# Attention with a quantized dense layer: the last tile's f product moved behind its sums, and the scaled copy of the sums shared by two engines

### What is the reference?

```python
xn = layernorm(x)                                    # no affine part
q, k, v = xn @ Wq.T, xn @ Wk.T, xn @ Wv.T
attn = softmax(causal(q @ k.T / 32))
w = clip(round(kernel / s), -8, 7) * s               # s = max|kernel| / 7
out = x + attn @ v + xn @ w + bias + (xn @ a) @ b
```

### What does the change do?

In the last own tile (15) the unit `f` now stands behind the last `x` instead of ahead of the first `t`. In every own tile the second half of the scaled copy to `pxn` is made by VectorE instead of ScalarE, at the place of the last `x` in VectorE's list; TensorE waits for both halves.

```diff
     p = NQ - 1
-    yield "f", p, 0
-    yield "f", p, 1
     yield "t", p, 0
     for b in range(n_chunks(p)):
         if b + 1 < n_chunks(p):
             yield "t", p, b + 1
         yield "x", p, b
+    yield "f", p, 0
+    yield "f", p, 1
     yield "pt", p, 0
...
                 if b == 0 and p >= 1:
                     t.wait_ge(a_px, p)
+                    t.wait_ge(v_px, p)
...
                 t.wait_ge(a_px, i + 1)
+                t.wait_ge(v_px, i + 1)
...
                 s.activation(out=pxn[:, 0:512], in_=ps_px[0][:, :], func=AF.Copy,
-                             scale=rinv[i % 2][:, 0:1])
-                s.activation(out=pxn[:, 512:1024], in_=ps_px[1][:, :], func=AF.Copy,
                              scale=rinv[i % 2][:, 0:1]).then_inc(a_px, 1)
...
+            elif kind == "x" and j == n_chunks(i) - 1:
+                v.wait_ge(t_c, idx(i, j) + 1)
+                v.wait_ge(v_rl, i + 1)
+                if pts:
+                    v.wait_ge(t_pt, pts)
+                v.tensor_scalar(out=pxn[:, 512:1024], in0=ps_px[1][:, :],
+                                scalar1=rinv[i % 2][:, 0:1], scalar2=None,
+                                op0=ALU.mult).then_inc(v_px, 1)
             elif kind == "pt":
+                pts += 1
```

More of the change, by code:

```diff
@@ L282, in build_nc @@
     v_xn, v_mx, v_mf, v_dg, v_lw = sem("v_xn"), sem("v_mx"), sem("v_mf"), sem("v_dg"), sem("v_lw")
-    v_lt, v_rl, v_pt = sem("v_lt"), sem("v_rl"), sem("v_pt")
+    v_lt, v_rl, v_pt, v_px = sem("v_lt"), sem("v_rl"), sem("v_pt"), sem("v_px")
     v_o = [sem("v_o0"), sem("v_o1")]
@@ L530, in vector_program @@
     def vector_program(v):
+        pts = 0
         v.memset(epsc[:, :], EPS).then_inc(v_eps, 1)
```

### What did one profiled run look like?

One profiled execution on the slowest core, in us unless ns is written; L12 is line 12 of the kernel. 1 busy time (PEld: TensorE's weight loads), 2 busy tenths in 40 slices (PEclk: granted clock), 3 DMA queues, 4 the chain that ended last, 5 costly groups with the idle time before them and its releaser, 6 DMA issues.

```text
span 598.5 us, 8311 instructions; the slowest of 8 cores (593.4 to 598.5 us)
## 1 busy us (share of the span) xinstructions
PE 497.6 (83%) x2656; PEld 242.6 (41%) x2704; DVE 222.4 (37%) x438; ACT 187.0 (31%) x385; POOL 75.0 (13%) x85
## 2 busy tenths in 40 slices
PE   4993966175456999999999999899989999999994
PEld 1442433142223454444454445344444444544441
DVE  3046328706276631512434353620433132221301
ACT  3014243132344530530232434243242323323130
POOL 7100403000000003210412110200110102010000
PEclk9997898569695999999999999999999999999998
DMA  8984994441000222502222321120100101010000
GB/s 114 150 204 144 294 221 116 14 131 71 1 0 2 71 72 106 177 0 71 106 106 107 106 79 64 71 72 1 70 1 36 37 2 70 1 71 1 6 32 35
DMA packets 15640, 45.33 MB, mean 76 GB/s; under 512 B 1872, under 2 KB 4176, under 8 KB 15600
## 3 DMA queue, kind: packets, MB, share of 16 engines
q0 software_dynamic: 10416, 27.40, 17.6%
q1 hardware_dynamic: 4896, 17.34, 9.9%
q10 hardware_dynamic: 288, 0.07, 0.1%
HBM read 42.83 MB, written 8.39 MB: 86 GB/s over the span
## 4 chain that ended last, share of the span: by engine, by line
PE 73%; DVE 11%; issue 8%; ACT 6%; DMA 1%; DVEq 0%; ACTq 0%; POOL 0%; POOLq 0%
PE bank L416 17%; PE bank L384 17%; PE bank L371 10%; PE bank L443 9%; PE bank L435 7%; PE bank L334 5%; PE bank L349 3%; PE bank L402 2%; ACT xnT L477 2%; DVE negm L577 2%; DVE xn L567 2%; DVE bst L547 2%; DVE weff L650 1%; ACT ptb L505 1%; PE bank L318 1%
## 5 line engine op out<-in xcount | busy, mean ns | idle before, releaser
L416 PE MATMUL bank<-xn,ptb 128*128 128x512 bf16 x527 | 129.2, 384 | 5.7 <-ACT ptb L505 4.6
L384 PE MATMUL bank<-xnT,qT 128*128 128x512 bf16 (+1 forms) x560 | 129.3, 371 | 5.1 <-ACT xnT L477 4.1
L492 ACT ACTIVATE pr<-bank,negm 128x512 bf16<-128x512 f32 (+1 forms) x72 | 47.7, 663 | 217.8 <-DVE negm L577 212.9
L577 DVE TENSOR_REDUCE negm<-bank 128x1 f32<-128x512 f32 (+1 forms) x72 | 47.6, 662 | 155.8 <-PE bank L384 112.1
L384 PEld LDWEIGHTS bank<-xnT,qT 128*128 128x128 bf16 x576 | 55.5, 99 | 61.4 <-issue 7.1
L371 PE MATMUL bank<-xnT,m_sb 128*128 128x512 bf16 x256 | 61.8, 405 | 14.8 <-ACT qT L482 13.5
L416 PEld LDWEIGHTS bank<-xn,ptb 128*128 128x128 bf16 x544 | 50.6, 99 | 56.3 <-issue 9.7
L435 PE MATMUL bank<-weff,xnT 128*128 128x512 bf16 x246 | 58.3, 379 | 2.7 <-ACT qT L482 2.3
L349 PE MATMUL bank<-identb_s,xn 128*128 128x128 bf16 x256 | 23.6, 246 | 44.5 <-DVE xn L567 33.5
L713 POOL DMA_DIRECT2D out<-xr x16 | 9.1, 569 | 349.4 <-DVE xr L621 349.4
L678 POOL TENSOR_TENSOR xr<-xr,biasb_s 128x1024 f32<-128x1024 f32 x16 | 37.8, 2364 | 78.3 <-DMA xr<-xown 78.3
(11 more groups left out here) (63 smaller groups left out, 342.7 us busy)
## 6 DMA issues: line engine op xcount, KB each, us to landing
xs<-xall SPq DMA_DIRECT2D x24, 512.0 KB, 4.5
xr<-xown POOLq DMA_DIRECT2D x16, 512.0 KB, 3.8
out<-xr POOLq DMA_DIRECT2D x16, 512.0 KB, 3.0
xnT<-xall SPq DMA_DIRECT2D x8, 512.0 KB, 9.5
xnT<-wker POOLq DMA_DIRECT2D x6, 512.0 KB, 8.1
xn<-wq POOLq DMA_DIRECT2D x8, 256.0 KB, 12.9
wv_sb<-wvT POOLq DMA_DIRECT2D x2, 1024.0 KB, 28.2
xn<-wk POOLq DMA_DIRECT2D x8, 128.0 KB, 12.8
```

The lines of the kernel that those rows point to most:

```text
L384: mm = t.matmul(ps_s[n % 2][:, 0:w], qT[:, cc * 512 + (p % 4) * 128:cc * 512 + (p % 4 + 1) * 128], tokens_T[:, b, cc, 0:w], start=(cc == 0 ...
L416: mm = t.matmul(ps_px[h][:, :], ptb[n % 2][:, k * 128:(k + 1) * 128], xn[:, L * C + h * 512:L * C + (h + 1) * 512], start=(L == 0), stop=( ...
L492: s.activation(out=pr[n % 8][:, 0:w], in_=ps_s[n % 2][:, 0:w], func=AF.Exp, bias=negm[p % 2][:, b:b + 1], scale=1.0, accum_out=lsum[p % 2] ...
L577: v.reduce_max(negm[p % 2][:, b:b + 1], ps_s[n % 2][:, 0:w], axis=AX.X, negate=True).then_inc(v_mx, 1)
```

### What were the times without the change?

| What | Value |
|---|---|
| time, median of 3 runs | 600.88 us (599.41 to 602.19) |
| span of the profiled execution, slowest core | 598.5 us (cores 593.4 to 598.5) |
| TensorE busy | 497.6 us, 83% of the span |
| VectorE busy | 222.4 us, 37% |
| ScalarE busy | 187.0 us, 31% |
| GpSimd busy | 75.0 us, 13% |
| chain that ended last | TensorE 73%, VectorE 11%, issue 8%, ScalarE 6% |
| VectorE's addition out of a 128x512 bank (L621), mean | 692 ns |

### What did the forecast say?

The prediction took TensorE to set the time at the end and VectorE's unbroken work to bound the stretch around 90 us. It summed -1.6 + 2.3 + 0.7 = +1.4 us to 602.3 us, range 598.8 to 605.5.

### What happened to the run time?

Change in run time: +0.55%.

The change made the kernel slower: 604.84 us median (603.81 to 607.95) against 600.93 us (599.41 to 603.54) of the kernel before, timed beside it; ratio 1.0055, 95% interval 1.003 to 1.008. In the profiled executions the spans of the cores went from 593.4 to 598.5 us to 599.7 to 603.7 us.

A forecast was written before the change was run, and what follows sets the result against it.

The forecast's parts named there:

- the delay of the early LayerNorm: Around 90 us, VectorE's copies for tiles 0 and 1 were to delay the LayerNorm that TensorE awaits by 2.3 us.
- A credit: Tile 2's 4.49 us diagonal would probably shrink and give back some of the early delay; no separate size given.
- The end: In the last tile, f behind the sums covers TensorE's wait for both scaled copies, taking 1.6 us off.
- Tile 3's copy: In the next stretch that VectorE bounds, this copy was to add perhaps 0.7 us.
- Later tiles: Before the end, odd tiles get diagonals later, even ones slightly earlier: about nothing in sum.
- the way to slower that the prediction named: Odd tiles' later diagonals hold up pxt, some 0.5 us in five tiles, with full early delay: about 605.5 us; slower 0.24.
- The halving of the copy: At the end, sharing the scaled copy with VectorE was to add nothing, since f covers it anyway.

### Why the prediction held only by its range

The prediction put 602.3 us, 1.4 us more than before, and gave "within 0.5%" the best chance. Measured were 604.84 us against 600.93 us, a ratio of 1.0055 (1.003 to 1.008): slower by a little over half a per cent. The time lies in the range of 598.8 to 605.5 us, close to its upper end, and the direction of the sum was right. One term of the sum was far too small, and that the time still lies in the range is partly luck: with that delay as it was measured on six of the eight cores, up to 8.0 us in place of 2.3 us, the sum is 608 us, beyond the range.

**Main cause: VectorE, which takes its operations strictly in order, stands until the last sums of tiles 0 and 1 are ready.** The change gave it half of the scaled copy of each tile's sums, and behind those places in its list are the maxima of the quantizing and the LayerNorm that TensorE needs next. From tile 0's scaled copy to that LayerNorm took 15.7 us on six of eight cores before and 23.3 to 23.7 us on all of them after. With f moved and the sharing left out of tiles 0 to 3 it was back at 15.7 us on five cores (on the other three GpSimd's bias additions held VectorE up), and that kernel was faster than the one before (ratio 0.9951, 0.9917 to 0.9984) although tiles 4 to 15 still shared. With tile 1 alone sharing, and f in its old place, the stretch was 21.07 us (median of the cores) and the ratio 1.0107 (1.0049 to 1.0165).

**The step that failed: the delay of the early LayerNorm was sized at 2.3 us and is 7.6 to 8.0 us on six cores, 4.8 and 3.7 us on the two others.** Two errors made it.

- *Tile 1's wait was left out.* For tile 0 the prediction let VectorE wait and copy, 2.9 us; compared on core 4, that place moves tile 1's diagonal (VectorE's next product in the list) by 2.17 us. For tile 1 it spoke of the copy ("takes some again") but not of the wait for the sums. They hang on the maxima of tile 3's scores, which VectorE itself makes late now (through ScalarE's exponential and the copy of the transposed probabilities), so VectorE idled 5.17 us ahead of a pass of 0.75 us. Before, it did 4.7 us of maxima from 98.15 us on, while the same sums were made. On core 4 this place adds 5.8 us: tile 2's diagonals begin 13.83 us after tile 0's copy instead of 5.86 us, 7.97 us later, of which 2.17 us come from tile 0. Up to 1.7 us of that is TensorE's clock, which the prediction did not count: after standing 4.83 us for the late probabilities, TensorE took 3.56 us for the eight matmuls of tile 1's sums, at a granted clock of 0.52 (1.2 GHz nearly throughout); before the change the same matmuls took 1.89 to 3.06 us, and with tile 1 alone sharing 1.89 us on five of the eight cores, at 1.00 (2.4 GHz).
- *A credit was taken from a row that only two cores had.* The rows came from the slowest core, where tile 2's diagonals took 4.49 us, and the prediction expected part of that back. On six cores they took 0.41 us, and there was nothing to give back. On the slowest core the credit came in full (0.41 us after the change), and the LayerNorm was 3.7 us late there. The long ones are GpSimd's bias additions: with these held until the diagonals were made, no core had a long diagonal and all eight had 15.7 to 15.8 us.

**Why 8 us became about 3.3 us in time.** For the most part the end gave it back. Moving f alone made the ratio 0.9950, about 3 us; 1.0055 divided by that leaves some 6 us for the sharing (an estimate across two sets of runs), close to the 1.0107 with tile 1 alone sharing. On core 4 the trace shows it: 8.0 us lost in the early stretch, 0.7 us at tile 3's copy and 2.7 us won at the end make 5.9 us, and from tile 0's copy to the end of the span it lost 5.8 us. A smaller part is that the metric is the slowest core. Before, the two cores with the long diagonal were the slowest (597.9 and 598.5 us) and had lost 3.2 and 4.3 us there already; they lost only 1.9 us more from tile 0's copy to the end, the six others 3.9 to 7.6 us. But core 4, with a short diagonal, came to 597.3 us before, so in that execution the long ones hid 1.2 us at most. By time (ratio 0.9977, 0.9947 to 1.0006, with the additions held) this part is not settled.

**The end: right, and somewhat larger.** Forecast were 1.6 us, the wait of TensorE for the scaled copies. With f moved and nothing shared, the stretch between the last two tiles' first additions was 25.17 us on all cores, against 26.95 or about 28.1 us before, and the ratio was 0.9950 (0.9912 to 0.9987). On the four cores with 26.95 us the gain of 1.8 us is close to the forecast wait. On the four where it was 28 us, the pause had a second price: windows of the last stretch of core 0 before, and of core 4 after (columns: stretch; its length; busy time with count of TensorE, its weight loads, VectorE, ScalarE and GpSimd; granted clock, DMA share, GB/s):

```profile
586.80:592.10 5.30, 5.28 (x16) 1.92 (x16) 0.69 (x1) 0.00 (x0) 0.00 (x0) 0.68 0.00 0
```

```profile
594.50:598.20 3.70, 3.61 (x16) 1.49 (x16) 0.69 (x1) 0.00 (x0) 0.00 (x0) 1.00 0.00 0
```

The last 16 matmuls took 5.28 us at a granted clock of 0.68, partly at the lower level of 1.2 GHz, behind a stretch with two pauses for the copies, and 3.61 us at 1.00 (2.4 GHz) where f had filled the first of them. Not every core's clock fell after the pauses: the four others before had the same ones (1.62 and 1.01 us), and took 3.61 us for these matmuls; core 2's granted clock was 1.00 there.

**The smaller terms: right.** Tile 3's copy was put at 0.7 us; from the first maximum of tile 4's scores to that of tile 5's took 24.16 us before and 24.81 us after on core 4, and on all cores 0.7 to 1.5 us more than before. Tile 2's place, of which the prediction did not speak, shows when a wait is free: VectorE stood 4.22 us there on core 4, but it had stood 8.69 us shortly before that point without the change, and from the late LayerNorm to the first maximum of tile 4's scores the core lost 0.4 us (the eight cores: from 1.5 us won to 1.4 us lost). Later tiles were put at nothing in sum: TensorE waited 3.1 us for the transposed sums before and 3.2 us after on the slowest core, so the way to slower that the prediction named, later diagonals of odd tiles that hold up the transposed sums, did not show; and sharing in tiles 4 to 15 on top of the moved f left the ratio where it was (0.9951 beside 0.9950). The halving of the copy was said to add nothing at the end, since f covers it; moving f alone gained as much. The prediction also read VectorE as busy without a pause up to that LayerNorm; the trace has pauses of 0.90 and 0.97 us there, small beside the 8 us.

### What carries over to other kernels?

Work given to an engine that is idle on average is paid where that engine's in-order list meets its first wait: look up what stands behind the new operation, and when its input is ready, separately for the first passes, where the list holds other work. If a wait feeds back (the input hangs on something that the same engine now does later), follow it round before sizing it. Take a row for a credit only when most cores show it, and when the metric is the slowest core, compare core by core.

### What did the runs show of the hardware?

A bias addition on GpSimd holds up VectorE's diagonal multiplications out of SBUF: up to 4.60 us for two instead of 0.41 us. On core 2 before, the first diagonal took 2.19 us and ended with the first addition, the second 2.39 us and ended with the second; where they began before any addition, as on core 4 before, two took 0.41 us. Other VectorE work under the same additions kept its time: two maxima over 1024 columns took 2.34 or 2.35 us beside them or behind them, and the scaled copy out of PSUM took 0.75 us on core 1 of the kernel that shares in tile 1 alone, where it overlapped an addition, as at the end of the kernel, where there was none.

The Trainium skill, on the page "SBUF — State Buffer", section "Who interferes with whom", says that VectorE and GpSimd share one port pair as an exclusive lock, that `tensor_scalar` in its two-port modes takes it, and that `tensor_reduce` on trn2 does not. The traces agree: 0.41 us against 4.49 us for two diagonals, 2.35 us for two maxima either way; in which mode the diagonals ran no trace shows.
